# Keys and queries of the next head pair made inside the attention of a pair, and normalization two groups ahead

## What was changed

The sweep makes keys and queries of pair 0 alone, straight into SBUF. All 16 groups of transposed tokens are stored to DRAM (before: the first 5), and keys and queries no longer go there. In the attention of pair p, units make keys and queries of pair p+1: a unit is 8 matmuls of 128 by 128 by 512, two of them behind the weighted sums of each of four steps; VectorE evicts it. Of the 40 slots of four steps in a pair, 16 hold a key unit and 5 a query unit (the fifth of 2 columns). Transposed tokens are loaded again for it, 1 MB a group, for each of 7 pairs. The weights of all pairs are loaded at the end of the windowed stage. VectorE normalizes two groups ahead, in pieces between the evictions of the values. The evictions at the end of a chunk are split in two: copies of the sums at once, and the rest behind the first unit of the next chunk.

```diff
         def kq_units(G):
-            return 16 if G < 5 else 8
+            return 2 if G < 5 else 1
 
         def kq_before(G):
             return sum(kq_units(i) for i in range(G))
+
+
+
+        def unit_keys(p, k):
+            return (k - 4) // 2 if p < NP - 1 and 4 <= k < 36 and k % 2 == 0 else None
+
+        def unit_queries(p, k):
+            return (k - 5) // 2 if p < NP - 1 and 5 <= k < 15 and k % 2 == 1 else None
+
+        def keys_before(p, k):
+            return 16 * p + (min(max(k - 4, 0) + 1, 32) // 2 if p < NP - 1 else 0)
 
 
...
             for G in range(NG):
-                if G < 5:
-                    e.wait_ge(s_xe, 4 * G + 4)
-                    e.dma_start(out=xT_d[G].rearrange("p (c t) -> p c t", c=8), in_=xT[G % 2]
-                                ).then_inc(s_xst[G % 2], 16)
+                e.wait_ge(s_xe, 4 * G + 4)
+                e.dma_start(out=xT_d[G].rearrange("p (c t) -> p c t", c=8), in_=xT[G % 2]
+                            ).then_inc(s_xst[G % 2], 16)
                 if G + 2 < NG:
                     e.wait_ge(s_nrm, 4 * G + 4)
                     e.dma_start(out=xs[G % 2],
                                 in_=g["x_all"][512 * (G + 2):512 * (G + 3), :].rearrange(
                                     "(b p) m -> p b m", p=128)).then_inc(s_x[G % 2], 16)
-                e.wait_ge(s_ke, kq_before(G) + 8)
-                e.dma_start(out=kT_d.rearrange("c p t -> p c t")[:, :, 512 * G:512 * (G + 1)],
-                            in_=kst[G % 2]).then_inc(s_kst[G % 2], 16)
-                if G < 5:
-                    e.wait_ge(s_ke, kq_before(G) + 16)
-                    w = 512 if G < 4 else 2
-                    e.dma_start(out=qT_d.rearrange("c p t -> p c t")[:, :, 512 * G:512 * G + w],
-                                in_=qst[:, :, 0:w]).then_inc(s_qst, 16)
                 e.wait_ge(s_ve, 4 * G + 4)
                 e.dma_start(
                     out=vP_d.rearrange("c p (b m) -> p c b m", m=128)[:, :, 4 * G:4 * G + 4, :],
@@ -223,14 +222,12 @@
                     e.dma_start(out=vw_d[G].rearrange("p (b m) -> p b m", b=4)[:, 0:(4 if G < 4 else 1), :],
                                 in_=vwst[:, 0:(4 if G < 4 else 1), :]).then_inc(s_vwst, 16)
 
...
+            e.wait_ge(s_wp, 80)
+            for p in range(NP - 1):
+                for G in range(NG):
+                    f = 16 * p + G
+                    if f >= 2:
+                        e.wait_ge(s_uk, f - 1)
+                        e.wait_ge(s_uq, 5 * ((f - 2) // 16) + min((f - 2) % 16 + 1, 5))
+                    e.dma_start(out=xT[f % 2], in_=xT_d[G].rearrange("p (c t) -> p c t", c=8)
+                                ).then_inc(s_ux[f % 2], 16)
+                    if G == 1:
+
+                        if p == 0:
+                            e.wait_ge(s_wpv, NWU)
+                        else:
+                            e.wait_ge(s_pv, 160 * p)
+                        e.dma_start(out=VP[:, 8192 * ((p + 1) % 2):8192 * ((p + 1) % 2 + 1)],
+                                    in_=vP_d[p + 1]).then_inc(s_lv[(p + 1) % 2], 16)
+            e.wait_ge(s_uk, 112)
+            for b in range(8):
+                e.dma_start(out=x1[b], in_=g["x_all"][128 * b:128 * (b + 1), :]
+                            ).then_inc(s_xr[b], 16)
 
...
         def vector_norm(e, G):
-            e.wait_ge(s_x[G % 2], 16 * (G // 2 + 1))
-            if G >= 2:
-                e.wait_ge(s_nrm, 4 * (G - 1))
-            stats_of(e, G, range(4), lambda b: xs[G % 2][:, b, :], 128, 8 * G, s_bn, s_ag, None, G)
+            vector_stats(e, G, (0, 1, 2, 3))
             spread_of(e, G, range(4), 128, s_ag, 4 * G + 4, s_ve1, s_rt, G, s_rr, s_nm)
-            for b in range(4):
+            vector_normals(e, G, (0, 1, 2, 3))
+
+        def vector_stats(e, G, blocks):
+            if blocks[0] == 0:
+                e.wait_ge(s_x[G % 2], 16 * (G // 2 + 1))
+                if G >= 2:
+                    e.wait_ge(s_nrm, 4 * (G - 1))
+            stats_of(e, G, blocks, lambda b: xs[G % 2][:, b, :], 128, 8 * G + 2 * blocks[0],
+                     s_bn, s_ag, None, G)
+
+        def vector_normals(e, G, blocks):
+            for b in blocks:
                 n = 4 * G + b
-                if n >= 2:
-                    e.wait_ge(s_tp, n - 1)
-                normalized(e, XN[:, 1024 * (n % 2):1024 * (n % 2 + 1)], xs[G % 2][:, b, :], G, b,
+                if n >= 4:
+                    e.wait_ge(s_tp, n - 3)
+                normalized(e, XN[:, 1024 * b:1024 * (b + 1)], xs[G % 2][:, b, :], G, b,
                            128).then_inc(s_nrm, 1)
 
...
             vector_norm(e, 0)
+            vector_norm(e, 1)
             for G in range(NG):
-                if G + 1 < NG:
-                    vector_norm(e, G + 1)
+
                 if G >= 2:
                     e.wait_ge(s_vst[G % 2], 16 * (G // 2))
                 for b in range(4):
                             in0=bank(4 + 2 * (n % 2) + h).rearrange("p (c m) -> p c m", c=4),
                             scalar1=eg[:, n:n + 1], scalar2=None, op0=AL.mult)
                     i.then_inc(s_ve, 1)
+                    if G + 2 < NG:
+                        if b == 0:
+                            vector_stats(e, G + 2, (0, 1))
+                        elif b == 1:
+                            vector_stats(e, G + 2, (2, 3))
+                        elif b == 2:
+                            spread_of(e, G + 2, range(4), 128, s_ag, 4 * G + 12, s_ve1, s_rt,
+                                      G + 2, s_rr, s_nm)
+                            vector_normals(e, G + 2, (0, 1))
+                        else:
+                            vector_normals(e, G + 2, (2, 3))
 
...
+            def unit_out(p, k):
+                G = unit_keys(p, k)
+                if G is not None:
+                    e.wait_ge(s_uk, 16 * p + G + 1)
+                    k0 = 8192 * ((p + 1) % 2) + 512 * G
+                    e.tensor_scalar(out=KT[:, k0:k0 + 512], in0=bank(6),
+                                    scalar1=b_k[:, p + 1:p + 2], scalar2=None, op0=AL.add
+                                    ).then_inc(s_uke, 1)
+                G = unit_queries(p, k)
+                if G is not None:
+                    e.wait_ge(s_uq, 5 * p + G + 1)
+                    q0, tw = NQ * ((p + 1) % 2) + 512 * G, 512 if G < 4 else 2
+                    e.tensor_scalar(out=QT[:, q0:q0 + tw], in0=bank(7)[:, 0:tw],
+                                    scalar1=b_q[:, p + 1:p + 2], scalar2=None, op0=AL.add
+                                    ).then_inc(s_uqe, 1)
+
             for it in range(NP * NC):
-                attention_end(it)
+                for k in range(8):
+                    unit_out(it // NC, 8 * (it % NC) + k)
+                    if k == 0 and it > 0:
+                        attention_end(it - 1)
+                sums_out(it)
+            attention_end(NP * NC - 1)
 
 
...
+            def unit(st):
+
+                it, t = st // 32, st % 32
+                p, k, quarter = it // NC, 8 * (it % NC) + t // 4, t % 4
+                G = unit_keys(p, k)
+                if G is not None:
+                    f = 16 * p + G
+                    if quarter == 0:
+                        e.wait_ge(s_ux[f % 2], 16 * (f // 2 + 1))
+                        if f == 0:
+                            e.wait_ge(s_wk2, 128)
+                        else:
+                            e.wait_ge(s_uke, f)
+                        if it > 0 and k % 8 >= 2:
+                            e.wait_ge(s_rec, it)
+                    for c in (2 * quarter, 2 * quarter + 1):
+                        m = 128 * (p + 1)
+                        i = e.matmul(bank(6)[:, :], w_k[:, c, m:m + 128], xT[f % 2][:, c, :],
+                                     start=(c == 0), stop=(c == 7))
+                    if quarter == 3:
+                        i.then_inc(s_uk, 1)
+                G = unit_queries(p, k)
+                if G is not None:
+                    f, tw = 16 * p + G, 512 if G < 4 else 2
+                    if quarter == 0:
+                        if 5 * p + G == 0:
+                            e.wait_ge(s_wq2, 128)
+                        else:
+                            e.wait_ge(s_uqe, 5 * p + G)
+                    for c in (2 * quarter, 2 * quarter + 1):
+                        m = 128 * (p + 1)
+                        i = e.matmul(bank(7)[:, 0:tw], w_q[:, c, m:m + 128], xT[f % 2][:, c, 0:tw],
+                                     start=(c == 0), stop=(c == 7))
+                    if quarter == 3:
+                        i.then_inc(s_uq, 1)
+
+            def denominators(it, units):
                 e.wait_ge(s_lo, it + 1)
+                if units > 0:
+                    e.wait_ge(s_uke, units)
                 if it > 0:
                     e.wait_ge(s_rec, it)
                 e.matmul(bank(6)[:, 0:CW], sel16[:, :], hi, start=True, stop=False)
...
                     scores(2 * st + 2)
```

(91 more changed lines are left out.)

## The computation

```python
def _L0_attn_ref(x, ...):                 # x: layer-normalized, (2, 8192, 1024)
    v = x @ w_v + b_v
    wqk = x @ w_wqk + b_wqk               # windowed attention, windows of 64
    ...
    wout = ...
    qk = x @ w_qk + b_qk
    q, k = jnp.split(qk, 2, axis=-1)      # 16 heads of 64
    dots = jnp.einsum('bhid,bhjd->bhij', q, k)
    dots = dots + g_bias
    attn = jax.nn.softmax(dots, axis=-1)
    out = jnp.einsum('bhij,bhjd->bhid', attn, vg)
    return (wout + out) @ w_out + b_out

x = x + _L0_attn_ref(_layernorm(x), ...)
x = x + _L0_ffn_ref(_layernorm(x), ...)
```

## Where the time went without the edit

| | |
|---|---|
| time, median of 3 runs | 3414.07 us (3379.76 to 3505.51) |
| the profiled execution: its own time, and span of the slowest core | 3380.95 us, 3379.4 us |
| TensorE matmul busy, whole span | 2638.1 us (78%) |
| ScalarE busy, whole span | 2373.8 us (70%) |
| VectorE busy, whole span | 787.9 us (23%) |
| key and query products, L556 | 1344 matmuls, between 53.7 and 750.6 us |
| exponentials of the attention, L933 | 2560, busy 1984.4 us |
| busy from 1100 to 3140 us (2040 us) | TensorE 1618.47, ScalarE 1910.27, VectorE 280.44 us |
| busy from 400 to 820 us (420 us) | TensorE 328.38, ScalarE 101.66, VectorE 133.12 us |
| TensorE's granted clock, 400 to 820 us and 1100 to 3140 us | 0.88 and 0.99 of full speed |

### One profiled run, no edit

One profiled execution on the slowest core, in us unless ns is written; L12 is line 12 of the kernel. 1 busy time (PEld: TensorE's weight loads), 2 busy tenths in 40 slices (PEclk: granted clock), 3 DMA queues, 4 the chain that ended last, 5 costly groups with the idle time before them and its releaser, 6 DMA issues.

```text
span 3379.4 us, 68444 instructions; the slowest of 8 cores (3365.9 to 3379.4 us)
## 1 busy us (share of the span) xinstructions
PE 2638.1 (78%) x26092; PEld 1049.7 (31%) x26092; DVE 787.9 (23%) x1025; ACT 2373.8 (70%) x3117; POOL 81.8 (2%) x95
## 2 busy tenths in 40 slices
PE   4787777788757887787887777887877877886888
PEld 2343333343332222222222222222222222223333
DVE  2313333323650111101101101101101011015654
ACT  2232222223449999999999999999999999993232
POOL 2000000000002000000000000000000001001110
PEclk9898888899969999999999999999999999998989
DMA  9533222243121010000001001001001003003111
GB/s 194 152 124 128 100 100 100 100 112 119 51 68 46 2 44 16 2 26 33 2 11 48 2 2 58 2 2 58 2 2 58 2 2 51 2 2 50 50 50 50
DMA packets 70459, 170.40 MB, mean 50 GB/s; under 512 B 6018, under 2 KB 43010, under 8 KB 65924
## 3 DMA queue, kind: packets, MB, share of 16 engines
q1 hardware_dynamic: 59492, 144.99, 12.3%
q0 software_dynamic: 10656, 21.04, 4.0%
HBM read 131.21 MB, written 55.84 MB: 55 GB/s over the span
## 4 chain that ended last, share of the span: by engine, by line
ACT 46%; PE 30%; issue 12%; DVE 8%; DMA 2%; ACTq 1%; DVEq 0%; another core or an unknown queue 0%; SPq 0%
ACT PT L933 45%; PE PS L556 8%; PE PS L570 7%; DVE MI L406 3%; DVE bst L316 2%; PE PS L790 2%; PE PS L757 2%; PE PS L807 2%; PE PS L614 2%; PE PS L815 2%; PE PS L688 2%; PE PS L538 1%; ACTq L932 1%; PE PS L706 1%; DMA XS<-x_all 1%
## 5 line engine op out<-in xcount | busy, mean ns | idle before, releaser
L933 ACT ACTIVATE PT<-PS 128x820 bf16<-128x820 f32 x2560 | 1984.4, 851 | 81.1 <-PE PS L688 39.6
L688 PE MATMUL PS<-QT,KT 64*128 64x410 bf16 x5120 | 886.7, 340 | 412.7 <-ACT PT L933 405.3
L706 PE MATMUL PS<-PT,VP 128*32 128x410 bf16 x10240 | 681.2, 343 | 1.6 <-issue 0.6
L688 PEld LDWEIGHTS PS<-QT,KT 64*128 64x128 bf16 x5120 | 287.4, 92 | 1142.9 <-issue 1142.6
L715 PE MATMUL PS<-PT,eg 128*1 128x410 bf16 x5120 | 442.2, 335 | 0.0
L427 DVE COPY MI<-PS 128x410 f32<-128x410 f32 x40 | 23.4, 584 | 1560.7 <-PE PS L715 1560.7
L556 PE MATMUL PS<-XT,KT 128*128 128x512 bf16 (+1 forms) x1344 | 289.3, 376 | 1.7 <-ACT QT L871 1.7
L570 PE MATMUL PS<-VP,XT 128*128 128x512 bf16 x1024 | 226.5, 382 | 3.3 <-DMA VP<-w_v 3.3
L706 PEld LDWEIGHTS PS<-PT,VP 128*32 128x32 bf16 x10240 | 154.2, 94 | 240.0 <-issue 240.0
L390 DVE TENSOR_SCALAR ST<-PS,eg 128x512 bf16<-128x512 f32 x128 | 90.2, 746 | 468.5 <-PE PS L570 468.5
L538 PE MATMUL PS<-id,XN 128*128 128x128 bf16 x512 | 59.8, 305 | 176.5 <-DVE XN L344 170.2
(11 more groups left out here) (96 smaller groups left out, 1248.2 us busy)
## 6 DMA issues: line engine op xcount, KB each, us to landing
XS<-x_all SPq DMA_DIRECT2D x16, 2048.0 KB, 10.9
kT_d<-VP SPq DMA_DIRECT2D x16, 1024.0 KB, 4.4
vP_d<-ST SPq DMA_DIRECT2D x16, 1024.0 KB, 5.4
KT<-kT_d SPq DMA_DIRECT2D x8, 2048.0 KB, 8.7
VP<-vP_d SPq DMA_DIRECT2D x8, 2048.0 KB, 14.0
XS<-x_all SPq DMA_DIRECT2D x16, 512.0 KB, 10.4
y<-XS SPq DMA_DIRECT2D x16, 512.0 KB, 2.6
xT_d<-XT SPq DMA_DIRECT2D x5, 1024.0 KB, 10.7
```

What stands on the lines that cost most here:

```text
L688: i = e.matmul(bank(2 * (n % 2) + h)[:, 0:CW], KT[r:r + 64, k0:k0 + 128], QT[r:r + 64, q0:q0 + CW], start=True, stop=True, tile_position=( ...
L706: e.matmul(bank(4)[32 * q:32 * q + 32, 0:CW], VP[:, v0:v0 + 32], PT[:, p0:p0 + CW], start=(j == 0), stop=(j == NJ - 1), tile_position=(0, ...
L933: e.activation(out=PT[:, 2 * CW * slot:2 * CW * (slot + 1)].rearrange("p (h t) -> p h t", h=2), in_=bank(2 * (n % 2), 2).rearrange("p (h t ...
```

## A guess before measuring

The prediction took the late x load plus VectorE to bound the sweep and ScalarE's exponentials to pace the attention, inserted matmuls exceeding the slack: 3380 - 240 + 115 = 3255 us, range 3175 to 3330 us.

## Timing with the edit

The kernel now needs 3.2% less time.

The changed kernel takes 0.968 of the time of the kernel before (95% interval 0.959 to 0.978), 3.2% less: 3272.8 us in its fastest run against 3379.8 us. The medians of four runs each, 3385.3 and 3397.0 us, lie closer together because in some runs of both kernels the cores of one die had a lower clock; the ratio leaves those out, but the profiled execution of the changed kernel has a little of it (granted clock 0.95 on cores 4 to 7, 0.96 on the others). It took 3303.0 us, with spans of 3250.8 to 3301.4 us by core (before: 3365.9 to 3379.4 us).

What follows compares the result with a forecast made beforehand.

Steps and rivals of the forecast that it cites:

- Both big terms: Whole kernel: 240 us gained in the sweep and 115 us given back in the attention.
- The sweep was forecast 240 us shorter: Sweep: at 28 us a group, 33 us for the first five, it ends near 525 us, gaining about 240 us.
- a load of x that is issued late: Sweep: x load issued behind the previous group's last value eviction lands some 15 us later; about 13 us of VectorE follow.
- The attention was forecast 115 us longer: Attention: 560 of 1280 steps carry inserted matmuls, each about 0.2 us over the slack, 115 us given back.
- the slack: Attention: the first score product of the pair ends some 0.25 us before ScalarE needs it.
- In the attention ScalarE sets the pace: Attention: ScalarE is the limit with two exponentials per 1.59 us; TensorE waits 0.40 us of that in one place.
- 0.43 us plus a change of shape: Attention: length of two inserted 512-column matmuls, 0.43 us by the sweep's 1.73 us for eight, plus an unsized shape change.
- VectorE's evictions and the added loads: Attention: evictions on VectorE and the loads were taken as free there.
- The way to the other side: Whole kernel: inserted pieces delay scores 0.45 us net, sweep stays 38 us a group, 3560 us; slower by over 2%: 0.06.

## Afterwards

### Why the prediction was right, and which term was off

The kernel got 3.2% faster because seven of eight pairs' key and query products left the sweep (the first stage, 16 groups of 512 tokens), while the same products, put into the global attention, gave back 160 us. What comes ahead of the attention got 266 us shorter, some 254 us of it by these products. The forecast was 3255 us in a range of 3175 to 3330 us; the runs that the ratio compares took 3272.8 to 3303.0 us. Both big terms had the right sign. That the sum came so close is in part luck: the gain was 26 us larger than forecast, and the loss 45 us larger.

- The sweep was forecast 240 us shorter, with 28 us a late group and 33 us a first one, held by a load of x that is issued late. The first exponential starts 266 us earlier (992.3 to 726.7 us, mean of the cores), and late groups take mostly 26 to 28 us, the first ones 31 to 34 us. Most of what the gain has over the forecast is in the last two groups, which wait for no load of x: 19 and 15.5 us, where the forecast had 28 us for each. The reason was right: with that load issued a group earlier, and nothing else changed, the sweep lost another 68 us and a late group fell to 23.8 us. The normalization two groups ahead is a small part: with the normalization put back to one group ahead and nothing else changed, the first exponential started 12 us later than in the changed kernel, and 5 us later than in another kernel with the changed kernel's sweep.
- The attention was forecast 115 us longer: 0.2 us beyond the slack for each of the 560 steps that carry two inserted matmuls. (A step is two blocks of 128 keys; the two matmuls are called a piece here.) It got 160 us longer. This is the term that was mis-sized, and the step that failed is the slack, "the first score product of the pair ends some 0.25 us before ScalarE needs it". There is none. With the inserted matmuls cut to 2 columns, a piece of 0.13 us still cost 0.067 us a step; 256 columns, 0.32 us, cost 0.163 us; 512 columns, 0.54 us, cost 0.268 us. It is half the piece each time, so a whole piece in two steps, and 560 x 0.268 = 150 us. The other 10 us are mostly one slot of four steps a pair that takes 8.4 us instead of 7.4 us, where a chunk ends. The 0.25 us were read from the end of the score product (2002.44 us) to the end of the exponential before (2002.70 us). But an exponential starts 0.10 us before the one ahead of it ends, and 0.16 us after its score product, also where ScalarE had idled for it: together these are all of it. The size of the whole term doesn't speak for a slack either: with the true piece, 0.54 - 0.25 = 0.29 us a step would have given 162 us and met the 160 us by luck, and with 256 columns the same slack would have left 0.07 us a step where 0.163 us were measured.
- "In the attention ScalarE sets the pace" was nearly right and led astray. Consecutive exponentials are 0.75 us apart, which makes 1.50 us a step, but the steps took 1.58 us: a loop over two steps through both engines sets them (second score product, weighted sums, first score product, two exponentials, and again), 3.165 us. What stands behind the weighted sums is inside that loop. What stands between the two score products is not: TensorE waited there for 0.40 and 0.24 us by turns, and that was real room, 0.38 us a step by 1.58 us less 1.20 us of TensorE's work. With the same two matmuls moved there, the attention took 2136.3 us instead of 2214.3 us and ScalarE hardly waited.
- The piece was sized at 0.43 us plus a change of shape. It is 0.54 us. The 0.11 us over 0.43 us come once a piece, whether it has one matmul or two, and we put them down to the change of array shape and back. With the two matmuls of a step placed apart, each held TensorE for 0.33 us, and the gain of the better place was spent on the second change: 2207.1 us.
- That VectorE's evictions and the added loads are nearly free in the attention was right: with the inserted matmuls 2 columns wide all of them remain, and of the 43 us that the attention is longer than before 38 us are the piece's own.
- The way to the other side, 3560 us, asked for 0.45 us lost per inserted piece and a sweep of 38 us a group. Neither came near.

### What to carry to other kernels

Before work is put into an engine's idle time, find the loop that sets the pace and ask whether the place is inside it: the same 0.54 us cost 0.27 us a step behind the weighted sums and 0.15 us between the score products (6.93 against 6.33 us in four steps). If the busiest engine shows a small regular gap (here 0.16 us in every four exponentials), it is not the limit by itself, and there may be no slack at all. The Trainium skill, Perfetto Trace Analysis, section Identifying Performance Opportunities, says that consistent bubbles on the engine that should be saturated can mean too few buffers for the next tile; the regular gap of before is such a bubble, and whether a third pair of score banks would close it was not tried. Nor were the two better places, the products between the score products and the load of x a group earlier, tried in one kernel.

When a stage loses its long pole, look at once at which transfer was hidden behind it. A load of x that had 1% of the chain of waits before had 7% after, and moving the lines that issue it brought another 68 us.

### What the runs showed of the hardware

- Two 128 by 128 matmuls of only 2 columns between products of other array shapes took 0.13 us of TensorE, one of 512 columns 0.33 us, and two 0.54 us.
- Between the end of a score product on TensorE and the start of the exponential that waited for it lay 0.16 us, and 0.14 us between the end of an exponential and the start of the score product that waited for it. Exponentials of 0.85 us that followed each other directly started 0.75 us apart.
- In the sweep TensorE went to the lower clock after it had idled for its inputs: with the early load, the granted clock was 1.00 over a wait of 2.22 us for normalized tokens (309 to 311.7 us, core 0), 0.50 from 313 to 316 us, and the eight key matmuls behind the transposes took 3.60 us, against 13.98 us for 64 value matmuls (1.75 us for eight) at full clock in the kernel before. Less waiting for x did not by itself keep the clock up; the mean grant of the sweep on that core was 0.88 with the late load and with the early one.
- From the same DMA queue, the load of x took 10.9 us as the median of its 16 issues before and 14.9 us after on the slowest core of each, and 12.2 and 13.2 us in the sweep of core 0. After the change one more store of 1 MB stood right ahead of it in most groups; that this store is the cause was not shown.
